# Attention weights scored between the halves of a record and attended in the same round

## The chip, the cores and the metric

One Trainium2 chip; the program runs on all 8 of its cores at once, each on its own 512 of the 4096 nodes. The metric is the device time in microseconds of the slowest core. The engines are TensorE (PE; its weight loads are PEld), VectorE (DVE), ScalarE (ACT), GpSimd (POOL) and SyncE (SP), each with its own instruction stream in program order; they wait for each other by semaphores.

## The reference, cut to what matters

```python
a   = (adj == 1)
agg = (a @ x) / a.sum(1)                       # layer 0, all 4096 rows of x
x1  = layernorm(x + agg @ W0.T + b0)
Wh  = x1 @ W1                                  # layer 1
f1, f2 = Wh @ a1, Wh @ a2
e   = leaky_relu(f1[:, None] + f2[None, :], 0.2)
att = softmax(where(adj > 0, e, -9e15), axis=1)
out = layernorm(x1 + elu(att @ Wh))
```

`adj` is 4096 x 4096, symmetric and sparse (a few ones in a row, and the diagonal). The exponential of the leaky ReLU of a sum is made from products: with e1 = exp(0.8 f1), e2 = exp(f2) and e2a = exp(0.2 f2), the weight of a pair is max(e1 e2, e2a) up to a factor that the softmax divides out.

## The kernel before, in words

Each core needs layer 1 for its own 512 rows, hence x1 of its own nodes and of all their neighbours. It first reads the columns of `adj` that belong to its own nodes, aggregates its own four tiles (128 nodes each; tiles c = 0 to 3), and makes a list of its neighbours outside. Then it gathers these neighbours in **records**: 128 nodes each, one node's whole row of `adj` and of x, by indirect DMA on POOL's queue. A record is gathered in two parts, `rec_first` and `rec_rest` (with the second half of the columns of `adj`), into five slots. There are twelve records, k = 0 to 11, whose nodes are tiles c = 4 to 15.

From here the program is a series of **rounds** r; every engine has a function `round_of(r)` and runs its rounds in order, with no planner: what is written first runs first. In round r:

- DVE (`binary`, L1007) turns the first half of record r into 0 and 1 (L1014), makes the mask (L1017), waits for the rest and turns the second half (L1020). Then it makes the masked weights, called scores here, of the tiles that `scores_of(r)` names (L1055): tiles 0 and 1 in round 4, 2 and 3 in round 5, 4 and 5 in round 6, 6 and 7 in round 7, 8 and 9 in round 8, then one a round. Last comes `chain_sums` (L976, eight small instructions on the aggregate of record r - 1).
- PE (`turn`, L706) transposes each half of record r (L717), attends, and aggregates record r against x @ W0.T in 32 matmuls (`aggregate`, L722; the matmuls are L731). Within the aggregate lie a transposition and a projection for an earlier tile (`chain_turn`, L698; `chain_project`, L704), at the places of `CHAIN_AT`. Attending (`attend`, L742; L749) adds a tile's weights times Wh to the result. Own tiles 0 and 1 are attended between the halves of `turn` in round 6, tiles 2 and 3 in round 7; any other tile in the round after its scores, ahead of the aggregate.
- ACT (L553) first makes the part `excess` of the weights (L550) of the tiles of `scores_of(r)`, then copies both transposed halves out of PSUM (`front`, L541), then finishes an earlier tile's projection (`chain_project`, L517: L522 to L533). Two buffers hold `weight`, so the excess of tile c waits until tile c - 2 is masked.
- POOL (L449) adds the bias, takes a reciprocal root for the sums of DVE (`chain`, L416) and gathers record r + 5 (L411, L413).

An aggregate cannot begin before ACT's copies of the same round, a turn not before DVE's halves. After the last record three more rounds finish the last tiles; of the last tile the weights are made half by ACT and half by DVE (`weigh`, L1036).

Of the kernel before, what the change touches and what calls it, by code (L numbers as in the profile page):

```python
# [38 lines left out]
OT = OWN // P  # L39
# [19 lines left out]
CHAIN_AT = ((1, 3), (5, 7))  # L59
EARLY = 2  # L60
# [20 lines left out]
CAUGHT_UP = 6  # L81
LEAST = 12
# [3 lines left out]
OWN_FRONT = FIRST_SCORES + 2  # L86
# [8 lines left out]
def build(nc, xt, own_t, x_own, rec_first, rec_rest, w0t, b0, w1_all, out):  # L95
    ctx = ExitStack()
    with ctx:
# [171 lines left out]
        f2a_ready = sem("f2a_ready")  # L269
        ends_ready, far_ready, far_turned, top_ready, wide_known = (  # L270
# [69 lines left out]

        def own_tiles(r):
            return [c for c in range(OT) if r == OWN_FRONT + c // 2]

# [134 lines left out]
        def _(act):  # L478
# [74 lines left out]
            def round_of(r, count, n):  # L553
                last = OT + count - 1
                for c in there(scores_of(r), count):
                    excess(c, pieces(c, last)[-1])
                if r < count:
                    front(r)
                if r == FIRST_SCORES - 1:
                    act.wait_ge(f1_rows_made, 1)  # L560
                    nc.scalar.activation(e1_rows[:], f1_rows_ps, ACT.Exp, scale=1 - ALPHA).then_inc(e1_rows_ready, 1)
                for c in there(chains_of(r), count):
                    chain_project(c)
# [54 lines left out]
        def _(pe):  # L618
# [87 lines left out]
            def turn(k, between):  # L706


                for half in range(2):
                    pe.wait_ge(binned, 2 * k + half + 1)  # L710
                    if k == 0:
                        pe.wait_ge(index_ready, 2)
                    else:
                        pe.wait_ge(copied_last if half else copied_first, k)
                    words = a01[:, k % 2, half * HALF:(half + 1) * HALF].bitcast(F32)
                    for j in range(NQ // 2):
                        mm = nc.tensor.transpose(ps[:, 2 + half, j * P:(j + 1) * P], words[:, j * P:(j + 1) * P], ident[:])  # L717
                    mm.then_inc(turned, 1)
                    if half == 0:
                        between()  # L720

            def aggregate(k):  # L722

                chains = list(zip(chains_of(k), CHAIN_AT))
# [17 lines left out]
            def attend(c, first, last):  # L742

                pe.wait_ge(prob_ready, c + 1)
                for t in range(OT):
# [10 lines left out]
            def round_of(r, count, n):  # L756
                first = 0

                def attend_own():
                    for c in own_tiles(r):  # L760
                        attend(c, first, OT + count - 1)

                if r < count:
                    turn(r, attend_own)
# [6 lines left out]
                attended = [c for c in there(scores_of(r - 1), count) if c >= OT]  # L771
                if r >= count:
                    for c in there(chains_of(r), count):
                        chain_turn(c)
                        if r == count and attended:

                            attend(attended.pop(0), first, OT + count - 1)
# [3 lines left out]
                if r < count:  # L781
# [43 lines left out]
        def _(dve):  # L825
# [181 lines left out]
            def binary(k):  # L1007
# [3 lines left out]
                if k >= 2:  # L1011
# [6 lines left out]
                                        ALU.is_gt, ALU.mult, saturate=False).then_inc(mask_ready, 1)  # L1018
                dve.wait_ge(rest_landed[k % REC_SLOTS], 16 * (k // REC_SLOTS + 1))
# [16 lines left out]
            def weigh(c, cols=slice(0, OWN)):  # L1036
# [4 lines left out]
                if c >= 2:  # L1041
                    dve.wait_ge(prob_ready, c - 1)
                nc.vector.tensor_scalar(weight[:, c % 2, cols], e1_rows[:, cols], e2[:, c:c + 1], e2a[:, c:c + 1],
                                        ALU.mult, ALU.max).then_inc(weight_ready, 1)
# [13 lines left out]
            def scores(c, last):  # L1058
# [4 lines left out]
                else:  # L1063
                    first, second = pieces(c, last)
                    weigh(c, first)
                    dve.wait_ge(weight_ready, c + 2)
                    nc.vector.tensor_tensor(prob_of(c)[:, first], weight[:, c % 2, first], mask[:, c, first],
                                            ALU.mult).then_inc(prob_ready, 1)
                    masked(c, second, prob_end_ready)
                    far_parts(last)  # L1070

            def round_of(r, count, n):
                if r < count:
                    binary(r)
# [5 lines left out]
                for c in there(scores_of(r), count):  # L1080
                    scores(c, OT + count - 1)
# [159 lines left out]
```

## Time and profile before

| | us |
|---|---|
| median of 3 runs | 157.2 |
| lowest and highest | 155.93, 157.53 |
| the profiled execution | 158.25 |
| its span on the slowest core (core 3) | 156.5 |
| spans of the eight cores | 151.4 to 156.5 |
| records gathered (core 3), from the first gather of round 0 on | about 52 to 129 |

All times in the rows are microseconds from the start of a core's span. In a timeline, a row is one instruction or several like ones in a row (x8), with its start, its length, and, in brackets, how long its engine had been idle before and what ended that. Instructions of one engine overlap a little, so steps are taken from one start to the next. Windows give the busy time of each engine in a stretch and PEclk, the granted TensorE clock as a share of 2.4 GHz: 1.00 is 2.4 GHz, 0.50 is 1.2 GHz.

### The profile page before, as it was taken

The numbers are of one execution on the slowest core, as the hardware profiler recorded it, in microseconds if no ns is written. First come the engines' busy times: TensorE is split into PE (matmuls) and PEld (weight loads), VectorE is DVE, ScalarE is ACT, GpSimd is POOL, SyncE is SP. The second block draws the span as 40 slices with busy tenths as digits, with TensorE's granted clock in tenths as the row PEclk, the third lists the DMA queues.
The fourth block names the chain that finished last, engine by engine and source line by source line (L and its number), as shares of the span: only waits on it lengthen the run. The fifth ranks groups of instructions, "written<-read, shape, count | busy, mean of one in ns | idle before, by whom it ended". The sixth has DMA issues, their size and how long they took to land.

```text
span 156.5 us, 2743 instructions; the slowest of 8 cores (151.4 to 156.5 us)
## 1 busy us (share of the span) xinstructions
PE 119.2 (76%) x905; PEld 104.4 (67%) x905; DVE 120.3 (77%) x303; ACT 65.9 (42%) x188; POOL 60.1 (38%) x68
## 2 busy tenths in 40 slices
PE   0290689949996597959199499999999999995800
PEld 0290678837885476837178387999998899994700
DVE  5157676999998996989494588999597979826592
ACT  3000598956000111554333736745274354557211
POOL 4000000301830679898637076988404124001011
PEclk9997555996999559999959869999999999998675
DMA  3899999997299999999999999999999830000002
GB/s 40 271 292 339 325 292 342 350 322 253 82 319 240 285 318 322 332 336 333 312 343 329 334 337 337 328 336 330 327 334 348 327 123 4 0 0 0 0 0 69
DMA packets 5928, 38.78 MB, mean 248 GB/s; under 512 B 845, under 2 KB 1358, under 8 KB 1998
## 3 DMA queue, kind: packets, MB, share of 16 engines
q0 software_dynamic: 3456, 27.32, 53.3%
q1 hardware_dynamic: 2016, 10.68, 21.5%
q10 hardware_dynamic: 434, 0.53, 1.2%
q8 instruction: 9, 0.15, 0.4%
q14 instruction: 13, 0.11, 0.3%
HBM read 40.04 MB, written 0.26 MB: 258 GB/s over the span
## 4 chain that ended last, share of the span: by engine, by line
DMA 37%; PE 24%; DVE 14%; issue 14%; POOL 6%; ACT 2%; POOLq 0%; DVEq 0%
DMA arena<-rec_rest,index 25%; DMA w_all_sb<-w_all 9%; PE ps L731 8%; PE ps L637 6%; PE ps L749 5%; POOL arena L411 3%; DVE weights L934 3%; DMA w0t_sb<-w0t 2%; PE ps L717 2%; DVE a L1020 2%; DVE xparts L873 1%; POOL arena L413 1%; POOL xb L454 1%; PE ps L704 1%; PE ps L656 1%
## 5 line engine op out<-in xcount | busy, mean ns | idle before, releaser
L731 PE MATMUL ps<-xparts,a01t 128*128 128x257 f16 x384 | 52.3, 288 | 2.3 <-ACT a01t L541 2.3
L731 PEld LDWEIGHTS ps<-xparts,a01t 128*128 128x128 fp8e5 x384 | 39.4, 103 | 9.5 <-issue 2.7
L421 POOL TENSOR_TENSOR rstd<-vare,minus_half 128x1 f32<-128x1 f32 x16 | 18.7, 1168 | 36.5 <-DVE vare L1002 36.5
L541 ACT ACTIVATE a01t<-ps 128x512 f32<-128x512 f32 x24 | 13.8, 598 | 31.9 <-PE ps L717 31.7
L717 PE MATMUL ps<-ident,a 128*128 128x128 f32 x96 | 14.9, 289 | 9.6 <-DVE a L1020 6.7
L626 PE MATMUL ps<-w0t_sb,arena 128*128 128x128 f32 x64 | 13.7, 402 | 8.2 <-DMA arena<-xt 7.0
L717 PEld LDWEIGHTS ps<-ident,a 128*128 128x128 f32 x96 | 11.3, 147 | 11.6 <-DVE a L1020 8.0
L626 PEld LDWEIGHTS ps<-w0t_sb,arena 128*128 128x128 f32 x64 | 13.0, 311 | 8.6 <-issue 8.6
L637 PE MATMUL ps<-xparts,own 128*128 128x257 f16 x128 | 16.4, 291 | 0.0
L637 PEld LDWEIGHTS ps<-xparts,own 128*128 128x128 fp8e5 x128 | 13.1, 104 | 2.5
L497 ACT ACTIVATE a<-arena 128x512 int8<-128x512 int32 x21 | 13.0, 630 | 2.8 <-DMA arena<-own_t 2.6
L749 PE MATMUL ps<-whs,weights 128*128 128x129 f32 x96 | 13.5, 299 | 0.0
L749 PEld LDWEIGHTS ps<-whs,weights 128*128 128x128 f32 x96 | 12.9, 215 | 0.0
L550 ACT ACTIVATE weights<-e_rows,e2s 128x512 f32<-128x512 f32 (+1 forms) x16 | 12.3, 806 | 0.2
L411 POOL DMA_INDIRECT arena<-rec_first,index x6 | 9.4, 1568 | 7.8 <-DVE mask L971 7.1
L1020 DVE TENSOR_SCALAR a<-arena 128x2048 fp8e5<-128x2048 int32 x6 | 7.8, 1296 | 5.9 <-DMA arena<-rec_rest,index 5.9
L1055 DVE SCALAR_TENSOR_TENSOR weights<-weights,e2s,mask 128x512 f32<-128x512 f32 (+1 forms) x12 | 8.6, 727 | 4.4 <-ACT weights L550 4.3
L429 POOL TENSOR_TENSOR x_own_sb<-x_own_sb,b_rows 128x512 f32<-128x512 f32 x1 | 1.3, 1267 | 25.8 <-DMA x_own_sb<-x_own 25.8
L522 ACT ACTIVATE x1t<-ps 128x128 f32<-128x128 f32 x16 | 4.5, 280 | 14.4 <-PE ps L698 14.3
L526 ACT ACTIVATE e2s<-ps,rstd 128x2 f32<-128x2 f32 x16 | 4.2, 264 | 14.1 <-PE ps L704 14.1
L880 DVE TENSOR_SCALAR own<-arena 128x2048 int8<-128x2048 int32 x8 | 9.7, 1218 | 0.0
L1020 DVE TENSOR_SCALAR a<-early_rec 128x2048 fp8e5<-128x2048 int32 x6 | 7.6, 1266 | 1.8 <-DMA early_rec<-rec_rest,early_index 1.2
(136 smaller groups left out, 208.1 us busy)
## 6 DMA issues: line engine op xcount, KB each, us to landing
arena<-own_t SPq DMA_DIRECT2D x8, 1024.0 KB, 13.0
arena<-xt SPq DMA_DIRECT2D x4, 512.0 KB, 8.5
x_own_sb<-x_own ACTq DMA_DIRECT2D x1, 256.0 KB, 12.6
w_all_sb<-w_all ACTq DMA_DIRECT2D x1, 129.0 KB, 14.3
out<-arena SPq DMA_DIRECT2D x1, 128.0 KB, 1.8
out<-arena ACTq DMA_DIRECT2D x1, 128.0 KB, 2.0
arena<-rec_first,index POOLq DMA_INDIRECT x6, 24.1
arena<-rec_rest,index POOLq DMA_INDIRECT x6, 24.9
```

The source lines that it names most:

```text
L411: pool.indirect_dma_start(rec_in(k)[:, 0:REC_FIRST], None, rec_first[:, :], where, **bound).then_inc(rec_landed[s], 16)
L421: nc.gpsimd.tensor_tensor(rstd[:, c % OT:c % OT + 1], vare[:, c % OT:c % OT + 1], minus_half[:, 0:1], ALU.pow).then_inc(rstd_ready, 1)
L497: nc.scalar.activation(junk[:, b], own_in[:, i % IN_SLOTS, b], ACT.Relu, accum_out=reach[:, (q - 1) * NB + b:(q - 1) * NB + b + 1]).then_i ...
L541: nc.scalar.activation(a01t[:, k % 2, half * N // 8:(half + 1) * N // 8].bitcast(F32), ps[:, 2 + half, :], ACT.Copy).then_inc(copied, 1)
L550: nc.scalar.activation(weight[:, c % 2, cols], e1_rows[:, cols], ACT.Relu, bias=e2a_minus[:, c:c + 1], scale=e2[:, c:c + 1]).then_inc(weig ...
L626: mm = nc.tensor.matmul(ps[:, XW_BANK + q % XW_BANKS, b * F:(b + 1) * F], xt_sb[:, (q * NB + b) * P:(q * NB + b + 1) * P], w0t_sb[:], star ...
L637: mm = nc.tensor.matmul(ps[:, OWN_BANKS[c], 0:XW], own01[:, q * NB + b, c * P:(c + 1) * P].bitcast(F8), xparts[:, q * NB + b, :], start=(i ...
L717: mm = nc.tensor.transpose(ps[:, 2 + half, j * P:(j + 1) * P], words[:, j * P:(j + 1) * P], ident[:])
L731: mm = nc.tensor.matmul(ps[:, 4 + k % 2, 0:XW], a01t_tiles[:, k % 2, q, :, b], xparts[:, q * NB + b, :], start=(q == 0 and b == 0), stop=( ...
L749: mm = nc.tensor.matmul(att_ps(t), prob_of(c)[:, t * P:(t + 1) * P], whs[:, c, :], start=(c == first and t % ATT == 0), stop=(c == last), ...
L880: nc.vector.tensor_scalar(own01[:, q * NB:(q + 1) * NB, :].rearrange("p b i -> p (b i)"), own_in[:, i % IN_SLOTS].rearrange("p b i -> p (b ...
L1020: nc.vector.tensor_scalar(a01[:, k % 2, HALF:N].bitcast(F8), adj[:, HALF:N], 1.0, -1.0, ALU.is_equal, ALU.mult, saturate=False).then_inc(b ...
```

## The change

DVE makes the scores of rounds 5 to 7 between the two halves of a record. Up to round 7 PE attends a tile in the round of its scores, after both halves of the turn (in round 4 after the aggregate), and own tiles are no longer attended inside the turn; round 8 attends nothing, and from round 9 on the order is the old one. ACT makes its part of the weights behind the copies: in round 4 for rounds 4 and 5, in rounds 5 and 6 for the round after; from round 8 on again ahead of the copies. In rounds 4 to 7 the single chain inside the aggregate sits at its end. At the very end the first half of the last tile's weights no longer waits for ACT's half.

The constants and ScalarE's part:

```diff
+CHAIN_LATE = ((5, 7),)
...
+SOON = 8
...
-OWN_FRONT = FIRST_SCORES + 2
...
             def round_of(r, count, n):
                 last = OT + count - 1
-                for c in there(scores_of(r), count):
-                    excess(c, pieces(c, last)[-1])
+
+                def excesses(k):
+                    for c in there(scores_of(k), count):
+                        excess(c, pieces(c, last)[-1])
+
+                soon = r + 1 < min(SOON, count)
+                if r >= SOON or r >= count:
+                    excesses(r)
                 if r < count:
                     front(r)
+                if r == FIRST_SCORES and r < count:
+                    excesses(r)
+                if soon and r >= FIRST_SCORES:
+                    excesses(r + 1)
```

TensorE's part:

```diff
-            def turn(k, between):
+            def turn(k):
...
                     mm.then_inc(turned, 1)
-                    if half == 0:
-                        between()
...
-                chains = list(zip(chains_of(k), CHAIN_AT))
+                chains = list(zip(chains_of(k), CHAIN_LATE if FIRST_SCORES <= k < SOON else CHAIN_AT))
...
                 pe.wait_ge(prob_ready, c + 1)
+                if c == last:
+                    pe.wait_ge(wh_copied, c + 1)
...
                 if r < count:
-                    turn(r, attend_own)
+                    turn(r)
...
-                attended = [c for c in there(scores_of(r - 1), count) if c >= OT]
+                attended = [c for k in (r - 1, r) if (k == r) == (k < SOON) for c in there(scores_of(k), count)]
+                if r == FIRST_SCORES and r < count:
+                    aggregate(r)
...
                 for c in attended:
                     attend(c, first, OT + count - 1)
-                if r < count:
+                if r < count and r != FIRST_SCORES:
                     aggregate(r)
```

VectorE's part:

```diff
-            def binary(k):
+            def binary(k, between):
...
                                         ALU.is_gt, ALU.mult, saturate=False).then_inc(mask_ready, 1)
+                between()
                 dve.wait_ge(rest_landed[k % REC_SLOTS], 16 * (k // REC_SLOTS + 1))
...
-                                        ALU.mult, ALU.max).then_inc(weight_ready, 1)
+                                        ALU.mult, ALU.max).then_inc(weighed_end, 1)
...
                     weigh(c, first)
-                    dve.wait_ge(weight_ready, c + 2)
+                    dve.wait_ge(weighed_end, 1)
                     nc.vector.tensor_tensor(prob_of(c)[:, first], weight[:, c % 2, first], mask[:, c, first],
                                             ALU.mult).then_inc(prob_ready, 1)
+                    dve.wait_ge(weight_ready, c + 1)
                     masked(c, second, prob_end_ready)
...
             def round_of(r, count, n):
+                def score():
+                    for c in there(scores_of(r), count):
+                        scores(c, OT + count - 1)
+
+                between = FIRST_SCORES < r < min(count, SOON)
                 if r < count:
-                    binary(r)
+                    binary(r, score if between else lambda: None)
...
-                for c in there(scores_of(r), count):
-                    scores(c, OT + count - 1)
+                if not between:
+                    score()
```

## Rows read from the trace of the kernel before

**Rows 1.** Spans and mean granted clock of two of the eight cores.
```profile
core 1: 152.4 us, clock 0.915
...
core 3: 156.5 us, clock 0.872
```

**Rows 2.** Windows on core 3: PE, PEld, DVE, ACT, POOL, PEclk, DMA, GB/s.
```profile
90.00:92.00 2.00, 2.00 (x11) 1.48 (x10) 1.92 (x6) 0.28 (x1) 1.21 (x1) 0.50 1.00 347
112.00:124.00 12.00, 11.68 (x105) 10.69 (x104) 9.26 (x20) 6.51 (x17) 1.87 (x2) 1.00 0.98 338
143.80:147.10 3.30, 3.30 (x18) 3.30 (x17) 1.87 (x9) 1.33 (x5) 0.00 (x0) 0.50 0.00 0
```

**Rows 3.** Timeline of core 3: PE in rounds 8 to 10.
```profile
112.62 0.39 PE L704 MATMUL ps<-w_all_sb,x1t 128*128 128x131 f32 x2
...
122.15 0.66 PE L717 MATMUL ps<-ident,a 128*128 128x128 f32 x4 [0.32 <-DVE a L1020]
122.64 1.95 PE L749 MATMUL ps<-whs,weights 128*128 128x129 f32 x16
124.43 1.06 PE L731 MATMUL ps<-xparts,a01t 128*128 128x257 f16 x8
...
128.36 1.04 PE L717 MATMUL ps<-ident,a 128*128 128x128 f32 x8
129.23 1.06 PE L749 MATMUL ps<-whs,weights 128*128 128x129 f32 x8
```

**Rows 4.** Timeline of core 3: DVE in rounds 8 and 9.
```profile
114.64 1.46 DVE L1055 SCALAR_TENSOR_TENSOR weights<-weights,e2s,mask 128x512 f32<-128x512 f32 x2 [0.28 <-ACT weights L550]
...
120.87 1.23 DVE L1020 TENSOR_SCALAR a<-arena 128x2048 fp8e5<-128x2048 int32 x1 [0.89 <-DMA arena<-rec_rest,index]
```

**Rows 5.** Timeline of core 3: ACT in rounds 4 and 8.
```profile
86.66 1.52 ACT L550 ACTIVATE weights<-e_rows,e2s 128x512 f32<-128x512 f32 x2
88.07 1.08 ACT L541 ACTIVATE a01t<-ps 128x512 f32<-128x512 f32 x2
...
113.69 1.53 ACT L550 ACTIVATE weights<-e_rows,e2s 128x512 f32<-128x512 f32 x2
115.28 1.08 ACT L541 ACTIVATE a01t<-ps 128x512 f32<-128x512 f32 x2
```

**Rows 6.** Timeline of core 3: PE in rounds 4 and 5.
```profile
85.81 1.03 PE L717 MATMUL ps<-ident,a 128*128 128x128 f32 x8
88.81 1.59 PE L731 MATMUL ps<-xparts,a01t 128*128 128x257 f16 x8 [1.96 <-ACT a01t L541]
...
94.37 1.03 PE L717 MATMUL ps<-ident,a 128*128 128x128 f32 x8
95.75 1.06 PE L731 MATMUL ps<-xparts,a01t 128*128 128x257 f16 x8 [0.34 <-ACT a01t L541]
```

**Rows 7.** Timeline of core 3: DVE in rounds 4 and 5.
```profile
87.61 1.45 DVE L1055 SCALAR_TENSOR_TENSOR own<-weights,e2s,mask 128x512 f32<-128x512 f32 x2 [2.46 <-ACT weights L550]
88.98 0.16 DVE L986 RECIPROCAL inv_deg<-ps 128x1 f32<-128x1 f32 x1
...
90.82 1.22 DVE L1014 TENSOR_SCALAR a<-early_rec 128x2048 fp8e5<-128x2048 int32 x1
...
92.35 1.22 DVE L1020 TENSOR_SCALAR a<-early_rec 128x2048 fp8e5<-128x2048 int32 x1
```

**Rows 8.** Chain that ended last, core 3: start, length, what; record 9's second part.
```profile
94.75 26.10 DMA arena<-rec_rest,index
```

**Rows 9.** Timeline of core 5: the start of round 4's aggregate on PE.
```profile
85.77 1.06 PE L731 MATMUL ps<-xparts,a01t 128*128 128x257 f16 x8 [1.96 <-ACT a01t L541]
```

**Rows 10.** Windows on core 5, right after that wait.
```profile
88.00:90.00 2.00, 2.00 (x20) 1.79 (x19) 2.00 (x3) 1.90 (x6) 2.00 (x2) 1.00 1.04 351
```

**Rows 11.** Timeline of core 3: the last three tiles attended on PE.
```profile
143.57 4.48 PE L749 MATMUL ps<-whs,weights 128*128 128x129 f32 x24
```

**Rows 12.** Timeline of core 3: the last tile's first half on DVE.
```profile
145.20 0.43 DVE L1067 TENSOR_TENSOR weights<-weights,mask 128x256 f32<-128x256 f32 x1 [0.56 <-ACT weights L550]
```

More of the change, by code:

```diff
@@ L269, in build @@
         f2a_ready = sem("f2a_ready")
+        weighed_end = sem("weighed_end")
         ends_ready, far_ready, far_turned, top_ready, wide_known = (
@@ L339, in there @@
             return [c for c in tiles if c < OT + count]
-        def own_tiles(r):
-            return [c for c in range(OT) if r == OWN_FRONT + c // 2]
         def pieces(c, last):
@@ L757, in round_of @@
                 first = 0
-                def attend_own():
-                    for c in own_tiles(r):
-                        attend(c, first, OT + count - 1)
                 if r < count:
-                    turn(r, attend_own)
+                    turn(r)
                 if r == FIRST_SCORES - 1:
@@ L774, in round_of @@
                         chain_turn(c)
-                        if r == count and attended:
+                        if r == count and attended and attended[0] != OT + count - 1:
                             attend(attended.pop(0), first, OT + count - 1)
```

## The prediction

> **What bounds the kernel now.** I read the cores first, then the windows, then the round engine by engine on core 3, the slowest: it took 156.5 us at a mean clock of 0.872, where core 1 took 152.4 at 0.915 [rows 1]. The windows show the DMA at a share of 0.98 from 112 to 124 us, with PE at 11.68 us of 12 [rows 2]: both are nearly full, so the question is which of them holds round 9, the last round in which a wait of PE for a record can be seen. There PE waits 0.32 us for the second half that DVE made, and DVE itself waited 0.89 us for that record's DMA [rows 3, 4]. The records therefore fix the start of round 9's aggregate at 124.43 us: rest landed, half made, turned, two tiles attended [rows 3]. From 124.43 to the end PE works nearly without a pause through aggregates 9, 10 and 11 and the last tiles, in an order that the change leaves alone. Time won before round 9 can thus not pass 124.43; time lost before it passes on as soon as PE or DVE comes there later than the record. Rounds 4 to 8 are to be laid out anew to see on which side of 124.43 they come out.
>
> **The change part by part, on core 3.** *Round 4, ACT.* Now the two excesses stand at 86.66 and the copies at 88.07; the aggregate follows 0.74 us after the copies begin, at 88.81, after 1.96 us of idle PE [rows 5, 6]. With the copies first they begin at 86.66, and the aggregate at 87.40: 1.4 us won. PE is then at the full clock, where an aggregate takes 3.93 us (124.43 to 128.36) [rows 3], so it ends at 91.33.
>
> *Round 4, the tiles.* PE attends tiles 0 and 1 behind it; two tiles take 1.79 us (122.64 to 124.43) [rows 3], to 93.12. A turn of both halves is 0.87 us of PE (128.36 to 129.23) [rows 3], a half 0.43, so round 5's first half is turned at 93.55.
>
> *Round 4, DVE.* The copies push the excesses back by 1.04 (86.66 plus 1.08 less the overlap of 0.04) [rows 5]. DVE idles for exactly these weights: 2.46 us until 87.61 [rows 7]. So tiles 0 and 1 are masked from 88.65, the eight instructions of the sums run from 90.02 and record 5's first half from 91.86 (88.98 and 90.82 plus 1.04 [rows 7]). First half and mask take 1.53 (90.82 to 92.35), then come, newly, tiles 2 and 3 at 1.37 (87.61 to 88.98): their weights were made in round 4 and cost nothing here, which hangs on ACT having them by 93.4, some 2 us after it can. The second half starts at 94.76 and ends after 1.23 us at 95.99 [rows 7, 4]. PE, in order, stands before that half from 93.55 to 96.03: **a new idle stretch of 2.5 us**. The half takes 0.43, tiles 2 and 3 take 1.79, and aggregate 5 starts at 98.25, where it now starts at 95.75 [rows 6]: 2.5 us late.
>
> *Rounds 5 to 7.* Each now holds a turn, two tiles and an aggregate on PE: 0.87 + 1.79 + 3.93 = 6.59 us. Scores between the halves and excesses behind the copies hide under this. Aggregate 7 starts at 98.25 + 2 x 6.59 = 111.43 and ends at 115.36.
>
> *Round 8.* Nothing is attended, but ACT's order is the old one while the chain before it sits at the aggregate's end. The projection runs 0.22 us before that end, at 115.14, where it now runs at 112.62 [rows 3]. Excess comes 1.07 us behind the projection and the copies 1.59 behind the excess (112.62, 113.69, 115.28) [rows 3, 5]: 116.21 and 117.80; aggregate 8 starts 0.74 later, at 118.54. PE has finished the turn at 115.36 + 0.87 = 116.23: **a second new idle stretch, 2.3 us**, which two tiles cover now. DVE masks 0.95 us after the excess begins (113.69 to 114.64 [rows 4, 5]), at 117.16; masking 1.37, sums 1.84, first half and mask 1.53, second half 1.23 [rows 7, 4] end at 123.13. PE turns it at 123.18 and not 122.15 [rows 3], and with the same 0.49 and 1.79 behind it aggregate 9 starts at 125.46: **1.0 us late**, with PE at 2.4 GHz throughout.
>
> *The clock.* A wait of 1.96 us at the aggregate's start in round 4 stands in the timelines of six cores. On five of them (cores 0, 2, 3, 4 and 7) the granted clock fell to 0.50, 1.2 GHz, soon after, as from 90 to 92 us on core 3 [rows 2]; on core 5 it stayed at 1.00 [rows 9, 10]. With it the aggregate of round 4 took 5.56 us (88.81 to 94.37) and not 3.93 [rows 6, 3]: 1.63 us a time. In the kernel before that loss is made up before round 9; behind the new idle stretches nothing is left to make it up. So the price of each new stretch lies between 0 (as on core 5) and 1.63; I take 1.63, since five of six cores paid and the new stretches are longer than 1.96. With the one in round 5 aggregate 8 starts at 120.17; with the one in round 8 it takes 5.56, to 125.73; turn and two tiles, 0.87 + 1.79, give 128.39: **4.0 us late**. With the first alone it is 1.0 + 1.63 = 2.7, with the second alone 118.54 + 5.56 + 2.66 = 126.76, 2.3.
>
> The Trainium skill ("TensorE: Matmul & The Clock Gate", section "HAM oscillation — how this bites in real kernels") describes a loop whose waits let the clock drop again at each step, and its rule warns of long gaps, among which neither of these would count. By that rule both stretches go free and the sum is 1.0 us; here the trace disagrees, as the wait of 1.96 us was followed by the drop on five cores of six.
>
> *The queues.* Sums 1.04 us later in round 4 put POOL's gather of record 9, which stands behind its part of them, 1.0 us later. Its second part is issued at 94.75 and 26.10 us on the way [rows 8], behind records 6 to 8 on full DMA engines [rows 2], which hides it; without that cover 1.0 us more. SP issues nothing in the rounds.
>
> *The end.* The last tile's first half waits 0.56 us for ACT now [rows 12], and that wait goes. But PE attends the last three tiles without a gap in 4.48 us, at 0.50 of the clock [rows 11, 2], and reaches the last tile after its weights. I take 0; at the full clock at most the 0.56.
>
> **The sum.** Against the profiled execution, 158.25 us (span 156.5): 158.25 + 4.0 = 162.2. The median of the runs shown is 157.2, 1.05 under it, so the forecast for a median is **161.2 us**.
>
> **The rivals.** (1) *One drop alone*, on the core that ends last: 2.3 to 2.7 us, 159.5 to 159.9. For it: core 5. Against: eight cores run, four of them within 2 us of the slowest, and the slowest sets the time. (2) *The clock holds* through both stretches: 1.0 us, 158.2; the page's rule would have it so. (3) *Not slower*: the clock holds and, the tail having moved against it, PE runs the last three tiles at 2.4 GHz. The place is the stretch from 143.57; 24 matmuls, at 1.79 for 16, are 2.7 us and not 4.48, 1.8 us less, of which the last tile's own weights (first half ready near 145.1) leave about 1.5. It decides from the point where that gain exceeds round 9's lateness, 157.2 + 1.0 - 1.5 = 156.7; if DVE also loses nothing in round 8, 155.7. For it: the tail's low stretch on core 3 begins only at 143.8 [rows 2], so a shift can move it away. Against: both drops have to fail on every slow core. (4) *ACT is not a round ahead*: with two weight buffers tiles 2 and 3 wait for the masking of 0 and 1. It would add to round 5; the layout gives some 2 us of room, so I give it 0.02.
>
> **Chances and range.** Two drops 0.50 (its own range 160 to 163), one 0.20, none 0.20, not slower 0.08, something later still 0.02. A change of 1%, 1.6 us, is about what a measurement of this kernel can tell from none: slower by more is two drops, one, and the last, 0.72; within 1% the clock that holds and 0.03 of the third, 0.23; faster by more the rest of the third, 0.05. The range goes from 156.9, which leaves out most of the third rival, to 163.0: the forecast with the gather's 1.0 uncovered and some more.
>
> **What would show it.** Right: on the slow cores PE idle over 2 us before round 5's second turn, ended by DVE, and over 2 us before aggregate 8, ended by ACT; PEclk 0.50 behind them; aggregate 9 starting some 4 us after its record could allow; DVE masking tiles 0 and 1 about 1 us later. Wrong: aggregate 9 of the slowest core still starting right behind a DVE wait for DMA [rows 4], with PEclk 1.00 from round 5 to 9; or record 9 landing at another time.

## The result, and the profile after

The changed kernel takes 160.42 us (159.67 to 162.68 in four runs) against 157.24 of the kernel before beside it: a ratio of 1.0201, 95% interval 1.0156 to 1.0247, or 3.2 us slower (2.5 to 3.9). The highest of the four was disturbed; such runs count in the medians, here and in the table below, but not in the ratios. The forecast was 161.2, in a range of 156.9 to 163.0. The profiled execution took 160.47 us, so it stands for the median without a correction; its slowest core is core 5. Cores after, with their span and mean granted clock, to be set beside [rows 1]:

```profile
core 0: 157.5 us, clock 0.884
...
core 5: 158.7 us, clock 0.873
core 6: 150.1 us, clock 0.911
```

The cores have spread: the fastest is quicker than any of before and the slowest 2.2 us later. The chain of work that ended last on the slowest core, by engine, shows what that core hangs on. Before (core 3) and after (core 5):

```profile
DMA 37%; PE 24%; DVE 14%; issue 14%; POOL 6%; ACT 2%; POOLq 0%; DVEq 0%
```

```profile
PE 38%; DVE 22%; DMA 21%; issue 9%; ACT 5%; POOL 3%; DVEq 0%; POOLq 0%; ACTq 0%
```

The share of the transfers has fallen, and those of PE and DVE have risen. The timeline of PE on core 5, from the turn of round 4 to aggregate 5, answers to [rows 6]:

```profile
84.16 1.03 PE L725 MATMUL ps<-ident,a 128*128 128x128 f32 x8
85.75 2.86 PE L737 MATMUL ps<-xparts,a01t 128*128 128x257 f16 x24 [0.56 <-ACT a01t L541]
...
91.64 0.60 PE L725 MATMUL ps<-ident,a 128*128 128x128 f32 x4
94.40 0.98 PE L725 MATMUL ps<-ident,a 128*128 128x128 f32 x4 [2.16 <-DVE a L1026]
95.17 3.31 PE L757 MATMUL ps<-whs,own 128*128 128x129 f32 x16
98.32 2.86 PE L737 MATMUL ps<-xparts,a01t 128*128 128x257 f16 x24
```

The idle 1.96 us ahead of aggregate 4 [rows 6] has shrunk to 0.56. In its place PE stands for 2.16 us before the second half of turn 5, ended by DVE. What comes behind that wait is slow: the half takes 0.77 us to the next start (it was counted at 0.43) and the two tiles 3.15 (counted at 1.79). DVE on the same core, with [rows 7] beside it, shows why the half is late:

```profile
86.93 1.45 DVE L1061 SCALAR_TENSOR_TENSOR own<-weights,e2s,mask 128x512 f32<-128x512 f32 x2 [2.52 <-ACT weights L550]
...
90.13 1.22 DVE L1019 TENSOR_SCALAR a<-early_rec 128x2048 fp8e5<-128x2048 int32 x1
91.27 0.48 DVE L1022 TENSOR_SCALAR mask<-early_rec,valid 128x512 fp8e5<-128x512 int32 x1
91.66 1.41 DVE L1061 SCALAR_TENSOR_TENSOR own<-weights,e2s,mask 128x512 f32<-128x512 f32 x2
92.99 1.36 DVE L1026 TENSOR_SCALAR a<-early_rec 128x2048 fp8e5<-128x2048 int32 x1
```

From 86.93 on DVE works without a pause. The weights that it waits for come 2.77 us after turn 4 began (86.93 less 84.16); before it was 1.80 (87.61 less 85.81 [rows 7, 6]). And two tiles now stand between the halves of record 5 (91.66 to 92.99). Rounds 8 and 9 on PE, answering to [rows 3]:

```profile
115.44 1.03 PE L725 MATMUL ps<-ident,a 128*128 128x128 f32 x8
118.44 1.88 PE L737 MATMUL ps<-xparts,a01t 128*128 128x257 f16 x8 [1.96 <-ACT a01t L541]
...
124.00 1.04 PE L725 MATMUL ps<-ident,a 128*128 128x128 f32 x8
124.87 1.95 PE L757 MATMUL ps<-whs,weights 128*128 128x129 f32 x16
126.66 1.06 PE L737 MATMUL ps<-xparts,a01t 128*128 128x257 f16 x8
```

Here is the second new wait, 1.96 us ahead of aggregate 8, and behind it the aggregate takes 5.56 us (118.44 to 124.00). Turn 9 then begins with no wait for a record, where before its second half waited 0.32 us for DVE and DVE 0.89 for the DMA [rows 3, 4]. The windows of core 5, with the columns of [rows 2], show the clock behind each wait, and that it was whole between them:

```profile
94.60:97.90 3.30, 3.30 (x17) 3.30 (x16) 3.16 (x10) 2.00 (x3) 2.74 (x3) 0.50 1.02 337
98.10:116.20 18.10, 18.10 (x164) 16.74 (x163) 12.57 (x27) 6.27 (x21) 11.50 (x9) 1.00 0.99 333
118.50:121.80 3.30, 3.30 (x16) 2.36 (x17) 3.16 (x11) 0.56 (x2) 1.39 (x1) 0.50 0.92 326
```

In the two windows at 0.50 PE is busy all the time and gets 17 and 16 matmuls through. The eight cores agree on the waits: 2.16 or 2.17 us in round 5 on all of them, and 1.96 in round 8 on six, 1.72 or 1.73 on two. The clock fell behind the first on cores 0, 2, 4, 5 and 7, behind the second on cores 0, 2, 4 and 5.

One number sums it up for each core: how long after record 9's rest has landed aggregate 9 starts (the landing of the record's last packet and the first matmul, from the trace). Before it was 3.58 or 3.59 us on seven cores and 4.09 on one, so the records set it on seven of the eight. After, for cores 0 to 7: 7.10, 3.58, 7.85, 3.96, 6.57, 6.95, 3.94, 7.75. The cores with both drops (0, 2, 4 and 5) or the first alone (7) are 3.0 to 4.3 us late; the three with none (1, 3 and 6) are 0 to 0.4 late.

Two spans of time make that lateness, and both can be read on every core. The **path** runs from the start of aggregate 4 to that of aggregate 9: 40.90 us on each of the four cores with both drops, 39.77 with the first alone, 38.59 on two of those with none. The **room** is the time from the start of aggregate 4 to the landing of record 9's rest, plus 3.59: 37.55 us on core 5 (85.75 to 119.71), 35.6 to 39.9 over the eight. Lateness is path less room, 40.90 - 37.55 = 3.35 on core 5.

### The profile page after: what moved, and what is told of

Read it like the earlier page. It is cut to its first block, busy times and chain, and to the rows that moved or that the text cites. A ratio compares the mean times of both kernels' runs of the same rounds, so it can differ in the third digit from the quotient of the medians.

```text
span 158.7 us, 2744 instructions; the slowest of 8 cores (150.1 to 158.7 us)
## 1 busy us (share of the span) xinstructions
PE 120.2 (76%) x905; PEld 104.8 (66%) x905; DVE 119.3 (75%) x303; ACT 64.9 (41%) x188; POOL 65.8 (41%) x68
## 4 chain that ended last, share of the span: by engine, by line
PE 38%; DVE 22%; DMA 21%; issue 9%; ACT 5%; POOL 3%; DVEq 0%; POOLq 0%; ACTq 0%
PE ps L737 20%; DMA arena<-rec_rest,index 10%; DMA w_all_sb<-w_all 9%; PE ps L757 9%; PE ps L725 4%; DVE own L885 4%; DVE weights L939 3%; DVE reach L892 2%; DMA w0t_sb<-w0t 2%; PE ps L714 2%; DVE xparts L878 2%; DVE a L1026 2%; ACT weights L550 2%; DVE own L1061 1%; PE ps L708 1%
## 5 line engine op out<-in xcount | busy, mean ns | idle before, releaser
L421 POOL TENSOR_TENSOR rstd<-vare,minus_half 128x1 f32<-128x1 f32 x16 | 25.4, 1587 | 33.0 <-DVE vare L1007 33.0
L647 PE MATMUL ps<-xparts,own 128*128 128x257 f16 x128 | 15.6, 281 | 0.0
L647 PEld LDWEIGHTS ps<-xparts,own 128*128 128x128 fp8e5 x128 | 12.6, 100 | 2.3 <-DVE own L885 0.2
L411 POOL DMA_INDIRECT arena<-rec_first,index x6 | 7.4, 1238 | 7.8 <-DVE mask L976 6.9
L413 POOL DMA_INDIRECT arena<-rec_rest,index x6 | 8.3, 1382 | 1.6 <-issue 1.6
```

The costliest lines, as they stand in the source:

```text
L421: nc.gpsimd.tensor_tensor(rstd[:, c % OT:c % OT + 1], vare[:, c % OT:c % OT + 1], minus_half[:, 0:1], ALU.pow).then_inc(rstd_ready, 1)
L647: mm = nc.tensor.matmul(ps[:, OWN_BANKS[c], 0:XW], own01[:, q * NB + b, c * P:(c + 1) * P].bitcast(F8), xparts[:, q * NB + b, :], start=(i ...
```

## The experiments

The theory was: the loss is two waits of PE that leave it without slack, and the low clock behind each; take a wait or the drop away and aggregate 9 falls back to 3.59 us behind its record. Rival A: the later DVE and ACT cost the time by themselves, with the clock at full. Rival B, for the runs that fill the waits: the clock is the whole loss. Ratios are against the kernel before on the same chip; "late" is the start of aggregate 9 beyond 3.59 us after record 9's rest. The first four runs' kernel before had a median of 156.91 us, the next four's 156.87, the next two's 157.17, the last two's 158.06.

| run | us | ratio (95%) |
|---|---|---|
| e1: after, single chain of round 7 early again | 157.25 | 1.0018 (0.9977 to 1.0058) |
| e2: after, round 5 laid out as round 4 | 157.43 | 1.0049 (1.0006 to 1.0091) |
| e3: after, both waits filled with idle products | 157.27 | 0.9998 (0.9948 to 1.0047) |
| e4: before, copies first in round 4 | 156.47 | 0.9968 (0.9924 to 1.0012) |
| e5: e1 and e2 together | 156.58 | 0.9974 (0.9930 to 1.0018) |
| e6: before, rounds 9 to 11 attend between the halves | 155.76 | 0.9940 (0.9906 to 0.9973) |
| e7: e6 and e4 together | 156.01 | 0.9961 (0.9930 to 0.9991) |
| e8: before, with the new last tile | 156.92 | 1.0015 (0.9980 to 1.0051) |
| e9: before, idle products ahead of the last tile | 156.11 | 0.9931 (0.9894 to 0.9969) |
| e10: e6 and e9 together | 155.34 | 0.9900 (0.9855 to 0.9945) |
| e11: the kernel of e3 again | 158.53 | 1.0029 (0.9996 to 1.0062) |
| e12: after, beside e11 | 161.81 | 1.0188 (1.0136 to 1.0241) |

**The wait of round 8 taken away (e1).** The chain inside aggregate 7 goes back to its early place, so that ACT has the excesses of round 8 done in time.

```diff
-                chains = list(zip(chains_of(k), CHAIN_LATE if FIRST_SCORES <= k < SOON else CHAIN_AT))
+                chains = list(zip(chains_of(k), CHAIN_LATE if FIRST_SCORES <= k < SOON - 1 else CHAIN_AT))
```

> The changed kernel with one place altered: in round 7 the chain inside the aggregate sits at its old place, after the second and fourth group, and not at the end. ACT's excesses of round 8 can then begin about 2.4 us earlier. Theory (both new idle stretches of PE cost, round 8's by itself and by the clock behind it): the 1.96 us of idle PE ahead of aggregate 8 shrinks under 0.5, PEclk stays 1.00 behind it, round 5's 2.16 us stays with its drop; aggregate 9 of the slowest core starts 2.5 to 3 us earlier, so about 157.7 us (157 to 158.5). Rival A (only the lateness of round 5 counts, PE being bound from there on): 160.4, no change. Rival B (the drop of the clock is all that costs, and it comes anyway): idle gone, but 0.50 behind round 8 stays, 159.5.

Measured: 157.25, 0.3 us over the kernel before (0.4 below to 0.9 above). PE on its slowest core, core 5, and the window behind the copies:

```profile
94.63 0.66 PE L725 MATMUL ps<-ident,a 128*128 128x128 f32 x4 [2.17 <-DVE a L1026]
...
117.03 1.06 PE L737 MATMUL ps<-xparts,a01t 128*128 128x257 f16 x8 [0.34 <-ACT a01t L541]
```

```profile
96.10:99.40 3.30, 3.30 (x17) 2.78 (x17) 3.30 (x7) 1.22 (x2) 2.94 (x2) 0.50 1.00 331
117.10:120.40 3.30, 3.30 (x31) 2.92 (x31) 3.16 (x12) 1.56 (x7) 1.57 (x1) 1.00 1.01 317
```

The wait in round 8 is 0.34 and the clock behind it stays at 1.00, 31 matmuls in 3.30 us where the changed kernel got 16 through. The wait of round 5 is still there, with drops on cores 0, 1, 5 and 6, and these are 0.7 to 1.5 us late. One edit in one line gives back nearly all of the loss: the path with the first drop is 37.97 us on three of these cores and 38.43 on core 5, where the changed kernel has 40.90. On core 5 the wait is 1.62 shorter (1.96 less 0.34), and from aggregate 8 to 9 it is 6.92 us (117.03 to 123.95) and not 8.22 (118.44 to 126.66).

**The wait of round 5 taken away (e2).** Round 5 runs as round 4 does: scores behind both halves, aggregate ahead of the tiles.

```diff
-                if r == FIRST_SCORES and r < count:
+                if r in (FIRST_SCORES, FIRST_SCORES + 1) and r < count:
                     aggregate(r)
...
-                if r < count and r != FIRST_SCORES:
+                if r < count and r not in (FIRST_SCORES, FIRST_SCORES + 1):
                     aggregate(r)
...
-                between = FIRST_SCORES < r < min(count, SOON)
+                between = FIRST_SCORES + 1 < r < min(count, SOON)
```

> The changed kernel with round 5 alone altered: DVE scores tiles 2 and 3 behind both halves of the record, as in round 4, and PE attends them behind aggregate 5. Rounds 6 to 8 stay. Theory: PE's 2.16 us before the second turn of round 5 shrinks to about 1.1, a length after which no drop was seen; aggregate 5 starts 3 to 4 us earlier; round 8 keeps its 2 us of idle ahead of the aggregate, but starts it 2 to 3 us earlier, so that aggregate 9 is back at its record: about 157.5 us (156.8 to 159), the spread being whether the clock drops in round 8. Rival A (round 8 alone sets the end): 160.4. Rival B (scores between the halves are what wins time, and moving them back loses it): over 160.5.

Measured: 157.43, 0.8 us over the kernel before (0.1 to 1.4). PE on core 0, its slowest, and two windows of it:

```profile
91.27 0.66 PE L725 MATMUL ps<-ident,a 128*128 128x128 f32 x4 [0.70 <-DVE a L1026]
...
114.36 1.22 PE L737 MATMUL ps<-xparts,a01t 128*128 128x257 f16 x8 [1.96 <-ACT a01t L541]
```

```profile
91.30:94.70 3.40, 3.40 (x31) 3.03 (x32) 3.26 (x11) 2.00 (x3) 2.71 (x4) 1.00 1.01 339
115.20:118.50 3.30, 3.30 (x17) 2.53 (x16) 3.20 (x8) 0.78 (x4) 2.17 (x2) 0.50 0.96 333
```

The wait of round 5 is 0.70, and no core loses its clock there. The wait of 1.96 in round 8 stays on four cores (0 to 3) and is 1.08 to 1.61 on the others; the clock drops behind it on cores 0, 1 and 3, which are 1.2 to 2.2 us late, with a path of 38.95 or 38.96. The two repairs do not add up: either one brings back 2.4 to 2.9 of the 3.2 us, as the path that is left is near the room, which differs from core to core, and only what sticks out of it on the slowest cores is paid.

**Both taken away (e5).** The edits of e1 and e2 in one kernel:

```diff
+                chains = list(zip(chains_of(k), CHAIN_LATE if FIRST_SCORES <= k < SOON - 1 else CHAIN_AT))
...
+                if r in (FIRST_SCORES, FIRST_SCORES + 1) and r < count:
...
+                if r < count and r not in (FIRST_SCORES, FIRST_SCORES + 1):
...
+                between = FIRST_SCORES + 1 < r < min(count, SOON)
```

> The changed kernel with both repairs at once: the chain of round 7 at its old place, and round 5 scored behind both halves and attended behind its aggregate, so that neither of the two idle stretches is left. Theory (records set aggregate 9 once the two stretches are gone): aggregate 9 starts 3.6 us after record 9's rest has landed on nearly every core, as in the kernel before; no drop of the clock from round 5 to round 9; 156.9 us, within 0.8 of the kernel before, and not faster than either repair alone by more than 0.7. Rival (the two losses add up and the change has a gain of its own that they hid): 154.5 to 155.5.

Measured: 156.58; aggregate 9 starts 3.58 or 3.59 us behind its record on all eight cores, and no stretch from round 5 to 9 shows 0.50. PE on core 2, its slowest, in round 9:

```profile
120.16 0.66 PE L725 MATMUL ps<-ident,a 128*128 128x128 f32 x4 [1.68 <-DVE a L1026]
120.66 1.95 PE L757 MATMUL ps<-whs,weights 128*128 128x129 f32 x16
122.44 1.06 PE L737 MATMUL ps<-xparts,a01t 128*128 128x257 f16 x8
```

PE stands there before the second half, 0.75 to 2.34 us by core. The records hold every core again. The kernel is back at the time of before, not under it, though the rest of the change is still in.

**The waits kept and filled (e3, e11).** PE multiplies two constant tiles into an unused bank, eight times between the halves of turn 5 and seven times behind turn 8; no wait for another engine is removed.

```diff
 SOON = 8
+FILL = {(5, 0): 8, (8, 1): 7}
...
+                    if (k, half) in FILL:
+                        for _ in range(FILL[k, half]):
+                            nc.tensor.matmul(ps[:, 6, 2 * P:3 * P], ident[:], ones[:], start=True, stop=True)
```

> The changed kernel, with PE given idle work in its two new idle stretches: 8 products of constants (128 x 128, 32 bits, about 0.22 us each) between the halves of round 5's turn and 7 behind round 8's, into a corner of PSUM that nothing reads. They leave all waits where they are and fill 1.5 to 1.8 us of each stretch. Theory (the clock's drops are the larger part of the loss): PEclk stays 1.00 behind both stretches on every core, aggregate 8 takes 3.9 us and not 5.6, and of the 3.2 us lost to before about 1 us (lateness) is left: 157.9 us (157.3 to 158.7). Rival A (the idle time itself is what costs, and the clock only shows it): 160.4 or, with the added work in the way, more. Rival B (all of the loss is the clock): 157.2.

Measured: 157.27, ratio 0.9998. Its interval (0.9948 to 1.0047) leaves room both for nothing and for part of the 1.0 us of lateness that the forecast counts beside the clock, so the kernel was run in more executions, beside the changed kernel itself.

> The changed kernel with idle work for PE in its two new idle stretches, run once more in more rounds, as its first interval (0.995 to 1.005) left open whether the lateness of 1.0 us that the forecast counts beside the clock's drops is there. Theory A (the lateness is real and lies on the slowest core's path): 0.7 to 1.2 us over the kernel before, 157.6 to 158.1. Theory B (the drops are all; lateness without them ends at the record on the cores that matter): within 0.4 us of the kernel before, 156.5 to 157.3, and aggregate 9 on the slowest core no more than 0.5 us later behind its record than the 3.59 us of before.

> The changed kernel itself, on the same chip and beside the same runs of the kernel before as the run with the idle stretches filled. Both theories expect 2.0% over the kernel before (1.5 to 2.5%), 160.0 us, with one or two drops of the clock between rounds 5 and 9 on the slowest core, and so 2 to 3 us between this run and the filled one. Rival (the loss belongs to the chip that it was first timed on): under 1%.

Measured: 158.53 filled and 161.81 unfilled, 1.0029 and 1.0188 of the kernel before. PE on core 3 of the filled kernel, its slowest:

```profile
94.50 1.95 PE L730 MATMUL ps<-ones,ident 128*128 128x128 f32 x16
96.82 0.66 PE L726 MATMUL ps<-ident,a 128*128 128x128 f32 x4 [0.37 <-DVE a L1030]
...
117.09 1.73 PE L730 MATMUL ps<-ones,ident 128*128 128x128 f32 x14
119.23 1.06 PE L741 MATMUL ps<-xparts,a01t 128*128 128x257 f16 x8 [0.41 <-ACT a01t L542]
...
123.15 0.60 PE L726 MATMUL ps<-ident,a 128*128 128x128 f32 x4
```

And two windows of it, behind each filled wait:

```profile
96.80:100.20 3.40, 3.38 (x30) 3.24 (x31) 3.26 (x11) 2.01 (x3) 2.97 (x3) 1.00 1.00 352
119.30:122.60 3.30, 3.30 (x31) 2.91 (x31) 3.16 (x11) 1.56 (x7) 1.40 (x1) 1.00 0.94 347
```

The idle products (L730) end before the work they precede could start (0.37 and 0.41 us of idle are left), so DVE and ACT are as late as in the changed kernel. But the clock stays at 1.00, and aggregate 8 takes 3.92 us (119.23 to 123.15). The path is 38.13 to 38.62 us on the eight cores. Aggregate 9 is 0 to 0.8 late on seven cores, and 2.4 on core 3, whose room is the least (35.8). Beside it the unfilled kernel, on its core 3:

```profile
97.59 0.65 PE L725 MATMUL ps<-ident,a 128*128 128x128 f32 x4 [2.16 <-DVE a L1026]
...
120.00 1.08 PE L737 MATMUL ps<-xparts,a01t 128*128 128x257 f16 x8 [1.97 <-ACT a01t L541]
```

Of the 3.0 us that the changed kernel lost in this pair (0.0188 of 158.06), filling took back 2.5 (0.0159) and 0.46 stayed (0.0029; the interval runs from 0.06 below nothing to 0.98). This is the run that separates the theories: rival A would have left the time as it was. Rival B, that the clock is the whole loss, cannot be told from the theory by the time, since the interval of the rest just reaches nothing. The trace speaks against it: core 3, the core that ended last, is 2.4 us late with the clock whole from round 5 to 9, where rival B allowed 0.5. It wins most of that back at the end, with 30.51 us from aggregate 9 to the end of its span, where the slowest cores of the kernel before and of the changed kernel take 32.1.

**The gain of round 4 alone (e4).** The kernel before, with the copies ahead of the excesses in round 4 and nothing else.

```diff
+                if r == FIRST_SCORES:
+                    front(r)
                 for c in there(scores_of(r), count):
                     excess(c, pieces(c, last)[-1])
-                if r < count:
+                if r < count and r != FIRST_SCORES:
                     front(r)
```

> The kernel before with one part of the change alone: in round 4 ACT copies first and makes its part of the weights behind. The 1.96 us of idle PE in round 4 shrinks to about 0.5 and the drop of the clock behind it goes, 3 us of PE in all. Theory (time won before round 9 is stopped by record 9's DMA): aggregate 5 starts about 1 to 3 us earlier on the slow cores, aggregate 9 does not move, 157.2 us (156.5 to 157.6). Rival (PE bounds the whole stretch, the records only just keep ahead): 154 to 155.5.

Measured: 156.47, not to be told from before. The wait of 1.96 [rows 6] is at most 0.60 on any core. But DVE gets its weights later, and PE now stands before both halves of turn 5, as on its slowest core, core 5:

```profile
91.43 0.66 PE L719 MATMUL ps<-ident,a 128*128 128x128 f32 x4 [1.42 <-DVE a L1016]
92.96 0.66 PE L719 MATMUL ps<-ident,a 128*128 128x128 f32 x4 [0.88 <-DVE a L1022]
```

So little is won: from the start of turn 4 to that of aggregate 5 it is 9.27 to 9.31 us on the three cores that do not wait inside turn 4, against 9.93 or 9.94 on the five of before with the drop there. That is 0.7 us, and not the 1 to 3 that were expected. DVE in round 9 on core 5 still waits for the record:

```profile
119.18 1.23 DVE L1022 TENSOR_SCALAR a<-arena 128x2048 fp8e5<-128x2048 int32 x1 [0.67 <-DMA arena<-rec_rest,index]
```

Aggregate 9 stays at 3.59 us behind its record on seven cores of eight and at 3.74 on one. The run wins too little ahead of the record to show by itself that the record is where time won ends; e5, in which PE stands and waits in round 9, does.

**The end (e8, e9).** First the change's new last tile in the kernel before, then idle products ahead of its last chain.

```diff
-                                        ALU.mult, ALU.max).then_inc(weight_ready, 1)
+                                        ALU.mult, ALU.max).then_inc(weighed_end, 1)
...
-                    dve.wait_ge(weight_ready, c + 2)
+                    dve.wait_ge(weighed_end, 1)
...
```

> The kernel before with one part of the change alone: at the very end the first half of the last tile's weights no longer waits for ACT's half. Theory: PE reaches the last tile after its weights wherever the clock is at 0.50 there, and gains at most about 0.2 us elsewhere, so 156.8 us (156.3 to 157.3), no change that can be told. Rival (the wait of 0.56 us lies on the path): 156.3 or less on every core.

```diff
                     for c in there(chains_of(r), count):
+                        if c == OT + count - 1:
+                            fill(6)
                         chain_turn(c)
```

> The kernel before with idle work for PE alone: 6 products of constants (some 1.3 us) ahead of the last tile's transposition, where PE waits 1.4 us for DVE's sums, into a corner of PSUM that nothing reads. No wait of the program changes. Theory (what the end costs is the clock: from aggregate 9 to the end the cores with a drop behind that wait take 32.1 us, those without 30.5): no core shows 0.50 while it attends the last three tiles, every core takes about 30.5 to 31.3 us from aggregate 9 to the end, and the slowest core is up to 1.6 us faster: 155.9 us (155.3 to 156.6). Rival (the drop comes from the whole end, not from this wait, or the last tile's weights set it): 156.9.

Measured: e8 156.92, no difference; DVE's wait of 0.56 us [rows 12] is gone, and nothing came of it. e9 156.11, 0.7% faster (0.3 to 1.1). PE at the end of its slowest core, core 3, and a window of it:

```profile
140.10 1.50 PE L744 MATMUL ps<-ones,ident 128*128 128x128 f32 x12
...
142.69 1.95 PE L753 MATMUL ps<-whs,weights 128*128 128x129 f32 x16
144.80 1.16 PE L753 MATMUL ps<-whs,weights 128*128 128x129 f32 x8 [0.16 <-DVE weights L1073]
```

```profile
143.00:146.00 3.00, 2.84 (x24) 2.49 (x22) 1.96 (x11) 1.29 (x6) 0.00 (x0) 1.00 0.00 0
```

The same 24 matmuls that took 4.48 us at 0.50 [rows 11, 2] now take 3.27 (142.69 to 145.96) with the clock at 1.00, and it is now that the last tile's weights are waited for (0.16).

**Turning the idea to where PE waits (e6, e7, e10).** In the kernel before, DVE makes PE wait between the halves of turn 9, 0.32 to 0.88 us on seven cores of eight (in turns 10 and 11 at most 0.34, on three), and the tiles that are attended ahead of the aggregate can stand there.

```diff
+MIDDLE = 9
...
+                    if r >= MIDDLE:
+                        for c in there(scores_of(r - 1), count):
+                            attend(c, first, OT + count - 1)
...
-                attended = [c for c in there(scores_of(r - 1), count) if c >= OT]
+                attended = [c for c in there(scores_of(r - 1), count) if c >= OT and not MIDDLE <= r < count]
```

> The kernel before with one order altered: from round 9 to round 11 PE attends the scored tiles between the halves of its turn, and not behind both. The order up to round 8 is that of before. Theory (from round 9 on PE has no pause, and what stands between a record's second half and its aggregate lies on the path): on cores where the second half of record 9 comes after the first, part of the 1.79 us of tiles 8 and 9 is done while PE would wait; aggregate 9 starts 0.3 to 1.2 us earlier against its record, about 2.4 to 3.3 us behind it and not 3.59; 156.0 us (155 to 156.7). Rival A (PE has no wait to fill, the work only changes places): 156.9. Rival B (the second turn comes later, so DVE's next half and ACT's copy come later): 157.5.

e7 adds the edit of e4 to it:

```diff
+MIDDLE = 9
...
+                if r == FIRST_SCORES:
+                    front(r)
```

> The same order from round 9 on, and in round 4 ACT copies first, as in the run that tried that alone, so that PE comes to round 9 up to 3 us earlier and waits there for the record. Theory: the tiles 8 and 9 then fit before the second half of record 9 on most cores, and aggregate 9 starts about 1.9 us behind its record's landing and DVE's half; the next records pace rounds 10 and 11; 155.5 us (154.5 to 156.5), faster than either alone. Rival (the end is set by records 10 and 11 on the slow cores too, so that nothing is left of it): 156.5 to 157.

e10 adds the idle products of e9 to it:

```diff
+MIDDLE = 9
...
+                        if c == OT + count - 1:
+                            fill(6)
```

> The kernel before with tiles attended between the halves of the turn from round 9 on, as in the run that tried that alone, and with the same idle work at the end. Theory (the two gains lie at different places of the slow core's path): their sum, 156.9 less 1.1 less about 1.0, 154.8 us (154.2 to 155.6), faster than both kernels and than either alone. Rival (earlier work before the end only makes the wait at the end longer, or the gains meet other cores): 155.7.

Measured: e6 155.76, 0.6% faster. Its PE on core 5:

```profile
120.05 0.60 PE L718 MATMUL ps<-ident,a 128*128 128x128 f32 x4
120.49 1.95 PE L750 MATMUL ps<-whs,weights 128*128 128x129 f32 x16
122.28 0.60 PE L718 MATMUL ps<-ident,a 128*128 128x128 f32 x4
122.71 1.06 PE L732 MATMUL ps<-xparts,a01t 128*128 128x257 f16 x8
```

The second half follows the tiles with no wait, and aggregate 9 follows the half at once; it starts 2.5 to 3.6 us behind its record on seven cores, where it was 3.58 or more. On core 5, which ended last, it is 3.73: PE reached the end of its first half at 120.49, after DVE had the second ready (119.01 plus 1.23), so it had no wait to fill. This profile thus shows no gain on the slowest core, and that the 0.6% comes from the filled wait is argued, not shown. In the profile of e10 aggregate 9 of the slowest core (core 5) starts 2.84 us behind its record. e7 missed: with the copies first in round 4 it was to come to 155.5, half a microsecond under what e6 was expected to take, and nothing was gained (156.01 against 155.76); its round 4 wins as little as that of e4, with PE standing 1.40 and 0.87 us before the halves of turn 5. e10 at 155.34 is the fastest, 1.0% under the kernel before (0.6 to 1.5), and half a microsecond over its expected value. Whether the two gains add up can't be told: 0.9940 x 0.9931 is 0.9871, inside its interval. It beats both kernels.

## Why the prediction was right, and which term was mis-sized

*What bounds the kernel.* Right. The records hold aggregate 9 at 3.59 us behind the landing (seven cores of eight before, all of them in e5), and time won earlier ends there: in e5 PE stands up to 2.34 us before the second half of record 9, and the kernel is no faster for it.

*Round 4.* Right: the wait ahead of the aggregate is 0.56, so 1.4 us less than 1.96, as forecast. DVE's weights come 0.97 us later after the turn's start (2.77 less 1.80), forecast 1.04.

*The wait in round 5.* Forecast 2.5 us, ended by DVE; 2.16 on core 5, ended by DVE. The mechanism is the one named, the two tiles between the halves behind weights that come later.

*The wait in round 8.* Forecast 2.3, ended by ACT; 1.96, ended by ACT, just under the 2 us that were named as the sign. e1 shows its cause, the chain at the end of aggregate 7.

*The price of the clock.* Forecast 1.63 us a drop. In round 8 aggregate 8 took 5.56 us, the forecast value to the digit. In round 5 the half and two tiles took 3.92 (94.40 to 98.32) and not 0.43 + 1.79 = 2.22, a price of 1.70. That nothing makes it up again held too: the path with both drops was forecast at 40.99 us (87.40 to 128.39) and is 40.90 (41.36 on the two such cores of the changed kernel's second profile); with the first alone at 39.69 (87.40 to 125.46, and 1.63), and is 39.77 on core 7; with the second alone at 39.36 (87.40 to 126.76), and is 39.25, 39.28 and 40.33 on the three cores of the second profile that had it (4, 3 and 1), of which core 1 lost the other 1.05 us before aggregate 8.

*The rule on the clock.* The granted clock was 0.50 behind the wait of 2.16 on five cores of eight and behind that of 1.96 on four of six. The Trainium skill ("TensorE: Matmul & The Clock Gate", section "HAM oscillation — how this bites in real kernels") warns of long gaps, among which neither wait would count; by it both stretches go free. The trace disagrees, with those cores. The cause beneath it, idle PE, is borne out by the filled kernel, in which the same stretches kept 1.00.

*The lateness without the clock.* **This term was mis-sized.** It was put at 1.0 us: a path of 38.06 without a drop (87.40 to 125.46) less a room of 37.03 (87.40 to 124.43). The path is right, 38.13 or 38.15 on five cores of the filled kernel. The room is what failed: it was read from one core of one execution and taken as the same for whichever core would end last. After, it was 37.55 on core 5, so the term there is 38.13 - 37.55 = 0.6 and not 1.0. Over the eight cores the room ran from 35.6 to 39.9, which makes the term anything from nothing to 2.5, and in the filled kernel it was 2.4 on the core that ended last (38.15 - 35.77); in time, with the waits filled, the whole cost measured 0.46 us (0.06 below nothing to 0.98 above). With 0.6 for 1.0 and the path 0.1 shorter, the 4.0 us of lateness become 3.35 on core 5, and that is most of the 0.8 us between 161.2 and the measured 160.4. Which room the slowest core gets is luck of the execution.

*The queues and the end.* The gather's delay stayed hidden: record 9 landed at 119.7 on core 5 and no instruction of round 9 waited for it. From aggregate 9 to the end of the span it is 32.1 us, before and after, where the tail's clock is low. The end's term, nothing, was right (e8); that the tail's low clock costs something is shown by e9, in the kernel before.

*The rivals.* One drop alone came about on core 7, with the path forecast for it, but not on the core that ended last. In the changed kernel's second profile it did: core 3, the slowest, had the second drop alone and was 2.6 us late (path 39.28, room 36.68). Two drops on the core that ended last, given 0.50, thus came about in one of two profiles, and there the number owes something to luck. The clock that holds did on three cores of eight, but not on the slowest. The not-slower rival's gain at the tail exists (e9), yet the change does not bring it: core 5's last three tiles start at 145.79 and are slow again:

```profile
144.76 0.33 PE L708 MATMUL ps<-ident,y 128*128 128x128 f32 x1 [1.39 <-DVE y L1009]
145.46 0.53 PE L714 MATMUL ps<-w_all_sb,x1t 128*128 128x131 f32 x2 [0.37 <-ACT x1t L522]
145.79 4.48 PE L757 MATMUL ps<-whs,weights 128*128 128x129 f32 x24
```

They take the same 4.48 us as in [rows 11], with the clock at 0.50 from 145.8 to 149.1, behind a wait of 1.39 us. ACT was a round ahead: DVE took the tiles of round 5 at 91.66 with no wait for it.

## What to carry to other kernels

Before work is moved, lay the receiving engine's order out instruction by instruction and look for the new waits of PE; each is priced twice, once as time and once for the clock behind it, and the second price can be the larger (2.5 of 3.0 us here). A gain that ends at a transfer's landing is worth nothing, and how much room the transfer leaves is to be read on every core, not on one; the idea of attending between the halves, moved to the rounds in which PE waits for the transfer, was worth 0.6%. A wait of PE that can't be removed may be cheaper filled with idle products.

## What was not expected

Nothing in the prediction counted on it that idle products could make the kernel before itself faster: 1.50 us of useless matmuls ahead of the last tile, in time that PE would have waited anyway, took 1.1 us off the whole (157.17 to 156.11).

The drop is not certain behind a wait of a given length. Of the 2.16 or 2.17 us in round 5, which all eight cores had, it came on five; in the next profile of the same kernel, where six cores had the 2.16, on three (5, 6 and 7). Shorter waits were followed by it too: the 1.39 us ahead of the last tiles above, and in e4, where PE stands some 1.4 and 0.9 us before the halves of turn 5 on every core, it came behind them on three (1, 4 and 6). What decides it on a given core stays open; no run here varied it alone.
